# Splitting large DMAs into one DMA for each contiguous block

**Trace summary.** One profiled execution on the slowest core, in us unless ns is written; L12 is line 12 of the kernel. 1 busy time (PEld: TensorE's weight loads), 2 busy tenths in 40 slices (PEclk: granted clock), 3 DMA queues, 4 the chain that ended last, 5 costly groups with the idle time before them and its releaser, 6 DMA issues.

```text
span 2873.0 us, 20734 instructions; the slowest of 8 cores (2843.6 to 2873.0 us)
## 1 busy us (share of the span) xinstructions
PE 1788.2 (62%) x7298; PEld 736.5 (26%) x7298; DVE 832.6 (29%) x994; ACT 537.5 (19%) x574; POOL 317.8 (11%) x168
## 2 busy tenths in 40 slices
PE   0011344779647784778457874787658864777686
PEld 0000111333213331333123331333223321333232
DVE  0001432342224332342233332343134232433111
ACT  0000111230123211221132211221122111321111
POOL 2001120210011110120011111111011111111000
PEclk9755667987779997899789987999779986999798
DMA  9999216332453146233442245323543245313433
GB/s 115 113 118 120 73 26 154 96 91 76 112 138 103 55 124 168 88 105 88 128 127 101 68 126 147 106 77 88 143 132 111 61 136 129 106 63 104 149 114 106
DMA packets 248263, 307.61 MB, mean 107 GB/s; under 512 B 83427, under 2 KB 165348, under 8 KB 247268
## 3 DMA queue, kind: packets, MB, share of 16 engines
q1 hardware_dynamic: 170788, 234.98, 26.8%
q0 software_dynamic: 5568, 37.75, 10.9%
q10 hardware_dynamic: 71808, 33.56, 4.7%
HBM read 310.42 MB, written 46.14 MB: 124 GB/s over the span
## 4 chain that ended last, share of the span: by engine, by line
PE 48%; DVE 14%; ACT 12%; another core or an unknown queue 8%; DMA 5%; issue 5%; POOL 4%; ACTq 2%; DVEq 0%; SPq 0%; POOLq 0%
PE C_ps L687 10%; PE D_ps L687 8%; PE A_ps L360 7%; DVE runs L498 6%; PE C_ps L572 4%; PE D_ps L572 4%; PE C_ps L739 3%; PE D_ps L739 3%; PE B_ps L739 3%; PE A_ps L739 3%; ACT sgb L697 3%; POOL denr L377 2%; DMA xbm<-x 2%; DVE denc L395 2%
## 5 line engine op out<-in xcount | busy, mean ns | idle before, releaser
L687 PE MATMUL C_ps<-y1T,wg_buf 128*128 128x512 bf16 x1536 | 397.3, 418 | 281.8 <-ACT sgb L697 129.2
L360 PE MATMUL A_ps<-xT,wq_buf 128*128 128x512 bf16 x1024 | 288.2, 445 | 327.1 <-DMA wq_buf<-wq_s 155.8
L520 POOL TENSOR_TENSOR runs<-qb,runs 128x1024 f32<-128x1024 f32 x64 | 148.7, 2342 | 1817.8 <-DVE states_sb L507 1817.8
L687 PE MATMUL D_ps<-y1T,wu_buf 128*128 128x512 bf16 x1536 | 348.7, 380 | 1.4 <-DVE hbuf L704 0.4
L687 PEld LDWEIGHTS C_ps<-y1T,wg_buf 128*128 128x128 bf16 x1536 | 156.4, 105 | 519.1 <-issue 386.5
L704 DVE TENSOR_TENSOR hbuf<-D_ps,sgb 128x1024 bf16<-128x1024 f32 x96 | 117.6, 1225 | 587.5 <-ACT sgb L697 587.5
L360 PEld LDWEIGHTS A_ps<-xT,wq_buf 128*128 128x128 bf16 x1024 | 111.9, 112 | 505.5 <-issue 431.6
L572 PE MATMUL C_ps<-wo_buf,concat 128*128 128x512 bf16 x512 | 174.7, 427 | 105.6 <-DVE concat L414 62.1
L697 ACT ACTIVATE sgb<-C_ps,cv_sb 128x1024 bf16<-128x1024 f32 x96 | 106.9, 1113 | 527.7 <-PE D_ps L687 446.4
L687 PEld LDWEIGHTS D_ps<-y1T,wu_buf 128*128 128x128 bf16 x1536 | 149.6, 98 | 186.8 <-issue 11.9
L389 PE MATMUL B_ps<-denr,bones_sb 128*128 128x512 bf16 x128 | 52.7, 505 | 224.3 <-POOL denr L377 181.1
(11 more groups left out here) (69 smaller groups left out, 1172.0 us busy)
## 6 DMA issues: line engine op xcount, KB each, us to landing
wq_buf<-wq_s SPq DMA_DIRECT2D x96, 512.0 KB, 4.5
wg_buf<-wg_s SPq DMA_DIRECT2D x96, 512.0 KB, 4.0
wu_buf<-wu_s SPq DMA_DIRECT2D x96, 512.0 KB, 5.0
wd_buf<-wd_s SPq DMA_DIRECT2D x384, 128.0 KB, 2.3
wo_buf<-wo_s SPq DMA_DIRECT2D x256, 128.0 KB, 2.8
out<-work ACTq DMA_DIRECT2D x8, 2048.0 KB, 8.5
xbm<-x POOLq DMA_DIRECT2D x8, 1024.0 KB, 9.0
wq_s<-wq POOLq DMA_DIRECT2D x6, 1024.0 KB, 36.5
```

The costliest lines, as they stand in the source:

```text
L360: t.matmul(o, a, b, start=f1, stop=f2),
L520: lambda v, q_=qv, r_=kvpart: v.tensor_tensor(r_.rearrange("p (o t) -> p o t", o=2), q_, r_.rearrange("p (o t) -> p o t", o=2), OP.mult),
L687: t.matmul(o, a, b, start=f1, stop=f2),
```

**Starting point.**

| what | value |
|---|---|
| median of 3 runs | 2858.2 us |
| the profiled execution's own time | 2874.69 us |
| its span on the slowest core | 2873.0 us |
| PE busy | 1788.2 us, 62% of the span |
| DVE / ACT / POOL busy | 832.6 / 537.5 / 317.8 us |
| DMA queue q1 (the streams), moved | 234.98 MB |
| DMA queue q0 (POOL's casting DMAs), moved | 37.75 MB |
| PE busy from 20 to 92 us, DMA share there | 0.00 us, 1.01 |
| PE busy from 440 to 757 us, DMA share there | 222.27 of 317 us, 0.37 |

**Task.**

```python
qkv = x @ w_qkv                              # [16, 2048, 3072], float32
q, k, v = split(qkv)                         # 16 heads of 64
q = elu(q) + 1; k = elu(k) + 1; kv = k * v
# out[t] = d * out[t-1] + x[t], for the decays a = sigmoid(alpha), b = sigmoid(beta)
run_kv_f, run_ks_f = decay_scan(kv, a), decay_scan(k, a)
run_kv_s, run_ks_s = decay_scan(kv, b), decay_scan(k, b)
out_f = q * run_kv_f / clip(sum(q * run_ks_f), 1e-6)
out_s = q * run_kv_s / clip(sum(q * run_ks_s), 1e-6)
x = layernorm(x + concat(out_f, out_s) @ w_out)
h = silu(x @ (w_gate / 127).T) * (x @ (w_up / 127).T)   # w_*: int32
x = layernorm(x + h @ (w_down / 127).T)
```

**Change tried.** Every DMA that moved several blocks of 128 rows is issued as several DMAs of one block each, with the same total of bytes. A conversion of four weight blocks becomes four DMAs of 256 KB written (28 become 112), each waiting group still counting all four. A weight stream of two blocks becomes two DMAs. The cast of x becomes four DMAs. The output store becomes eight, each of 128 rows by 512 columns, and its one semaphore becomes one for each `work` buffer.

```diff
@@ -169,7 +169,7 @@
     ch_yt = mkch("ch_yt")
     ch_w = {key: [mkch(f"ch_w_{key}{i}") for i in range(6 if key in ("wo", "wd") else 3)]
             for key in ("wq", "wg", "wu", "wo", "wd")}
-    ch_od = mkch("ch_od")
+    ch_od2 = [mkch("ch_od0"), mkch("ch_od1")]
 
     prog = Prog()
 
@@ -233,13 +233,14 @@
             for c0 in range(0, n, csz):
                 c1 = min(c0 + csz, n)
                 ch = mkch(f"cc_{key}_{c0}")
-                prog.op("gpsimd",
-                        lambda g, d=dst[c0:c1], z=src[c0:c1]:
-                            g.dma_start(out=d, in_=z),
-                        waits=([(ch_xt, 4 * 16)] if mwait else []),
-                        inc=ch, inc_n=16)
                 for mi in range(c0, c1):
-                    conv_ready[key][mi] = (ch, 16)
+                    prog.op("gpsimd",
+                            lambda g, d=dst[mi], z=src[mi]:
+                                g.dma_start(out=d, in_=z),
+                            waits=([(ch_xt, 4 * 16)] if mwait else []),
+                            inc=ch, inc_n=16)
+                for mi in range(c0, c1):
+                    conv_ready[key][mi] = (ch, (c1 - c0) * 16)
 
     wq_cval = {}
     wg_cval = {}
@@ -264,15 +265,15 @@
                     lambda g, d=dst, z=src: g.dma_start(out=d, in_=z),
                     waits=[(ch_m, slot_g[sl])], inc=wch, inc_n=16)
         else:
-            src = scratch[mi0:mi0 + 2].rearrange("a p m -> p a m")
-            dst2 = buf[:, sl * 2048:(sl + 1) * 2048].rearrange(
-                "p (a m) -> p a m", a=2)
             rdy = [conv_ready[key][mi0], conv_ready[key][mi0 + 1]]
             assert all(r is not None for r in rdy), (key, mi0)
-            prog.op("sync",
-                    lambda s, d=dst2, z=src: s.dma_start(out=d, in_=z),
-                    waits=rdy + [(ch_m, slot_g[sl])],
-                    inc=wch, inc_n=16)
+            for a in range(2):
+                dst2 = buf[:, sl * 2048 + a * 1024: sl * 2048 + (a + 1) * 1024]
+                prog.op("sync",
+                        lambda s, d=dst2, z=scratch[mi0 + a]:
+                            s.dma_start(out=d, in_=z),
+                        waits=rdy + [(ch_m, slot_g[sl])],
+                        inc=wch, inc_n=16)
         cval[ci] = (wch, wch.n)
 
     def stream_half(sg, key, buf, scratch, src3, slot_g, cval, k, h2, ridx):
@@ -311,13 +312,13 @@
         if sg in xcast_done:
             return xcast_done[sg]
         s, st = divmod(sg, NST)
-        xsrc = x_in[s, st * ST:(st + 1) * ST, :].rearrange(
-            "(c p) f -> p c f", p=128)
-        prog.op("gpsimd",
-                lambda gg, z=xsrc: gg.dma_start(
-                    out=xbm.ap().rearrange("p (c f) -> p c f", c=NCH), in_=z),
-                waits=[(ch_v, g["xbm_v"]), (ch_xt, g["xbm_t"])],
-                inc=ch_xc, inc_n=16)
+        for c in range(NCH):
+            xsrc = x_in[s, st * ST + c * 128: st * ST + (c + 1) * 128, :]
+            prog.op("gpsimd",
+                    lambda gg, z=xsrc, d=xbm[:, c * DM:(c + 1) * DM]:
+                        gg.dma_start(out=d, in_=z),
+                    waits=[(ch_v, g["xbm_v"]), (ch_xt, g["xbm_t"])],
+                    inc=ch_xc, inc_n=16)
         xcast_done[sg] = ch_xc.n
         return ch_xc.n
 
@@ -589,7 +590,7 @@
                     a_=stat[:, so_ + c * 2 + h2: so_ + c * 2 + h2 + 1]:
                         v.scalar_tensor_tensor(
                             o, p_, 1.0, xx, OP.mult, OP.add, accum_out=a_),
-                    waits=[(ch_m, m_wave), (ch_od, g_work[wl]),
+                    waits=[(ch_m, m_wave), (ch_od2[wl], g_work[wl]),
                            (ch_v, g_stat[wl])], inc=ch_v)
                 r1_half[c][h2] = v_r1
             if a_next_gen is not None and h2 == 1:
@@ -813,14 +814,17 @@
             g_stat[wl] = ch_v.n
         v_out_ready = ch_v.n
 
-        odst = out_d[s, st * ST:(st + 1) * ST, :].rearrange(
-            "(c p) f -> p c f", p=128)
-        prog.op("scalar",
-                lambda s_, d=odst, z=work[wl]: s_.dma_start(
-                    out=d, in_=z.ap().rearrange("p (c f) -> p c f", c=NCH)),
-                waits=[(ch_v, v_out_ready)], inc=ch_od, inc_n=16)
-        n_out_dma[0] += 1
-        g_work[wl] = ch_od.n
+        for c in range(NCH):
+            for hf in range(2):
+                odst = out_d[s, st * ST + c * 128: st * ST + (c + 1) * 128,
+                             hf * 512:(hf + 1) * 512]
+                zsl = work[wl][:, c * DM + hf * 512: c * DM + (hf + 1) * 512]
+                prog.op("scalar",
+                        lambda s_, d=odst, z=zsl: s_.dma_start(out=d, in_=z),
+                        waits=[(ch_v, v_out_ready)], inc=ch_od2[wl],
+                        inc_n=16)
+                n_out_dma[0] += 1
+        g_work[wl] = ch_od2[wl].n
 
     emit_xcast(0)
     emit_conversions()
@@ -831,7 +835,8 @@
         emit_BCD(sg, nxt)
         run_gen(nxt)
 
-    prog.op("scalar", lambda s_: s_.nop(), waits=[(ch_od, 16 * n_out_dma[0])])
+    prog.op("scalar", lambda s_: s_.nop(),
+            waits=[(c, c.n) for c in ch_od2 if c.n])
 
     block = e(nc.Block())
     prog.replay(block)
```

**Estimate beforehand.** The prediction took the opening to be bound by DMA engines full with weight conversions while PE waits for streamed weights, and later sub-tiles by PE and its feeding chains. Sum: 2858 - 50 + 10 = 2818 us, range 2735 to 2875.

**After the run.** Faster: a run takes 3.5% less time than it did.

The kernel after takes 2778.06 us (median of 9 runs, 2756.73 to 3037.02); the kernel before, run again beside it, 2887.22 us (median of 10, 2851.93 to 3059.31). The time after is 0.965 of the time before, 95% interval 0.9587 to 0.9714: some 100 us faster, where 40 us had been forecast.

What follows compares the result with a forecast made beforehand.

Steps and rivals of the forecast that it cites:

- half the packet, half the time of a stream, 28.5 us: Opening: quarter-size conversions move in 16 KB packets, not 32 KB, so a weight stream needs 28.5 us instead of 57.
- The 47.3 us to landing: Opening: profile figure for how long a 512 KB stream sharing the DMA engines with the conversions takes to land.
- what follows keeps its spacing: After the third pair's last matmuls, forecast at 290 us instead of 340.16, later work keeps its spacing: 50 us gained.
- the split streams and output stores are off the path: Splitting weight streams and output stores was taken to be off the path, with no term in the sum.
- x in four DMAs costs 1.5 us in each of seven sub-tiles: Seven later sub-tiles: three more POOL issues for x, about 0.5 us each, 7 x 1.5, some 10 us lost.
- Packets of 2 KB: Opening: if conversion packets shrank to 2 KB rows, the gain could reach 150 us.
- The strongest way to the other side: Opening: 256 KB conversions use half the engines, taking up to twice 270 us; time near 3050 us; over 2% slower: 0.13.

**Why the forecast direction held and the gain was more than twice as large.**

The forecast was 2818 us, 40 us less than before: 50 us gained in the opening, 10 us lost to more issues. The measured time is 0.965 of the time before, about 100 us less. The direction was no luck, since the mechanism that the forecast named is the one that the runs show. But the gain of each stream was taken too small, the loss did not come, and about 29 of the 100 us come from the output store, which the forecast had put at nothing.

**The main cause** is the size of the packets that the weight conversions put into the DMA engines. At the start, conversions and weight streams share 16 engines that are full until about 300 us, and each engine takes one packet of the one queue and one of the other in turn: 694 packets of conversions and 690 of streams between 110 and 250 us. Before, a stream's 2 KB packets stood behind packets of 32 KB that took 4.6 us each; with 256 KB conversions these are 16 KB and take 2.2 us. The streams that PE waits for came 22.7 us apart in place of 55.8 us. With the conversions alone split the kernel took 2788.39 us against 2861.09 us (0.9744): 72.7 of the 100 us. Keeping the 28 large conversions, but walking them in rows of 2 KB, took 2742.47 us (0.9581): the number of DMAs is not what matters. Conversions of half the size, whose packets stay at 32 KB, brought the streams 42.2 us apart and gave no gain that the times show (0.9992, 0.996 to 1.0024).

The Trainium skill, "DMA: Bandwidth & Descriptors", section "Queues, rings and completion order", says that an engine goes round its queues packet by packet, and takes a whole packet of typically 9 to 17 descriptors before it moves on. The trace agrees that the engines take turns; if its packet records are descriptors, it does not agree on how much one turn holds: from 112 to 117 us before, 16 packets of the conversions and 16 of the streams were begun, of each as many as there are engines, and not 9 or more of the streams for each engine. The page's "Rules for kernel authors" advise at least 1 MiB per DMA for bandwidth. Here both queues together moved 117 GB/s from 110 to 250 us with conversions of 1 MB and 127 GB/s with those of 256 KB, so the large ones brought no bandwidth, and they held up the queue beside them.

**The step "half the packet, half the time of a stream, 28.5 us" had the right mechanism and took its effect too small.** The forecast counted only large packets. The closing packet that each DMA puts on each engine takes a turn as well, and it is over at once (9 ns in the packet records). A conversion of 1 MB gives an engine two large packets and one closing one; a conversion of 256 KB gives one and one. So a stream waits for 9 large packets (18 x 1/2) where it waited for 11.3 (17 x 2/3), and each takes half as long: 22.7 us apart in place of 55.8 us. The third pair's last matmuls started at 246.76 us, not at the forecast 290. (The 47.3 us to landing, which the forecast read as the time of a stream beside the conversions, is a median over twelve streams, five of which were issued when the conversions were over and took some 4 us. The sum did not rest on it.)

**The step "what follows keeps its spacing" failed, the other way.** What followed was the fourth pair of heads' groups. Before, its last matmuls came 37.5 us after the third pair's (377.67 and 340.16 us), and waited for no stream, since the last conversion had ended at 296.5 us. After, conversions lasted until 306.5 us, and the fourth pair's streams still came one by one: its last matmuls started at 307.54 us, 61 us after the third's. The two rows, before and after:

```profile
377.67 3.61 PE L360 MATMUL A_ps<-xT,wq_buf 128*128 128x512 bf16 x16 [0.16 <-issue]
```

```profile
307.54 4.00 PE L361 MATMUL A_ps<-xT,wq_buf 128*128 128x512 bf16 x9 [10.30 <-DMA wq_buf<-wq_s]
```

So of 93 us at the third pair 70 us were left at the fourth, and 66.9 us where x of the second sub-tile is issued (380.8 us after, 447.7 us before).

**The step "the split streams and output stores are off the path" failed for the stores.** A store's bytes are waited for by nothing, but it shares the engines with the weight streams of the next output projection. With the store alone split the kernel took 2832.22 us against 2861.09 us (0.9893), and the projection 34.2 us in place of 38.8 us in each later sub-tile. Before, one store of 2 MB held up a stream for 2.47 us in one sub-tile, PE went idle and its granted clock fell to 1.2 GHz, and two matmuls after it took 1.06 us in place of 0.60. The sign was in the profile of before: 20.7 us of PE waiting for that projection's weights, eight times, up to 4.2 us. Packets of half the size go with about a third of this gain (the store in two DMAs of 2 KB packets left the projection at 37.1 us); the rest goes with its being issued in eight pieces over some 5 us, which is argued and not shown by a run of its own.

**The step "x in four DMAs costs 1.5 us in each of seven sub-tiles" failed.** PE's wait for the transposed x was 138.6 us before and 136.5 us after. Four issues take 2.2 us of POOL in place of 0.8, but the transposes that wait for all of x start 8.5 us after the first issue, and 8.3 us before (1955.07 - 1946.55 us and 2061.13 - 2052.82 us): the issues overlap with the transfer. Over all cores and later sub-tiles the mean is 8.7 us after and 9.0 us before. With the streams and x alone split, cores at the same granted clock took 2853.1 to 2856.4 us in the mean of a die against 2850.1 to 2860.8 us before, and not 10 us more.

**The alternatives named in the forecast.** Packets of 2 KB, for which up to 150 us was named, did not come of this change, but the run that made them (the 28 conversions walked in rows) gained 119 us. It gained no more because the opening's bound moved: the output projection of the first sub-tile met conversions still under way and took 97.7 us in place of 33. The strongest way to the other side, a small conversion on half of the engines, did not happen: the DMA share from 65 to 300 us stayed between 0.98 and 1.01.

What stays open: how the store's eight issues let the weight streams through, and why PE's clock fell after a wait of 2.47 us and not after a pause of 2.85 us in the same stage of the kernel after. The split streams by themselves are no gain: their spacing in the opening is 59.0 us in place of 55.8.

**What to carry to other kernels.**

Where two DMA queues are busy at once, ask how large the packets of each are, not only how many bytes: in all these kernels the queue with small packets moved at one packet for each packet of the other. If the urgent stream is the one with small packets, cut the bulk transfer finer (smaller DMAs, or an access order with short contiguous rows); a transfer that nobody waits for is on the path if it shares the engines with one that PE waits for. An idle gap of a few us costs PE more than the gap, if its clock falls in it: here 5.2 us for a wait of 2.47 us.

**What was not expected of the hardware.**

The alternation is one to one to within 4% in six kernels (694 to 690 packets, 896 to 896, 1774 to 1777, 1728 to 1732, 688 to 690, 579 to 560), with packets of 2 KB, 16 KB and 32 KB against those of 2 KB, and closing packets of 4 bytes take turns too. A contiguous cast of 1 MB or 512 KB from DRAM to DRAM moves in packets of 32 KB written, one of 256 KB in packets of 16 KB. With casts in rows of 2 KB the engines as a whole were no slower than with large pieces: 132 GB/s over all queues from 110 to 250 us, against 117 GB/s before.
